# Attention scores from quadrants of 32 partitions: row groups in place of masked keys

### What is the reference?

```python
# plain attention (x: 8 x 512 x 128)
scores = einsum('bhqd,bhkd->bhqk', q, k) / sqrt(8)
out = einsum('bhqk,bhkd->bhqd', softmax(scores), v)
# attention with relative positions
p   = (pe @ wp).reshape(2 * S - 1, H, 8)       # pe: sines and cosines of the distance
ac  = einsum('bihd,bjhd->bhij', q, k)
bd  = einsum('bihd,phd->bhip', q, p)[:, :, i, i - j + S - 1]
att = softmax((ac + bd) / sqrt(8))
```

### What was edited?

The four heads of a group now lie in four quadrants of 32 partitions. In a quadrant, row 0 carries the maximum (in `qrep`) against a one (in `krep`), and three blocks of 8 rows carry the parts of q and k. A score matmul reads the 32 partitions of its head; the masked copies and GpSimd's work on them are gone. In a `max` tile with relative positions the position matmul comes first and the score matmul second. The rotation matmuls (`rot`) also read one quadrant. The transposed maxima are added to `qrep` by VectorE over 128 partitions, where ScalarE copied 32. A wait for `pv` is written for tiles in blocks of eight; the tiles keep their order (t, then h).

```diff
+PROBS = tuple((t, h) for t in range(TT) for h in range(HG))
...
-        put(16 * g - 27, "mask", g)
...
-                elif what == "mask":
-
-                    pool.wait_ge(pair_free, PAIR["rep", g, 0] + 1)
-                    settle()
-                    for h in range(HG):
-                        ins = pool.tensor_scalar(kmask[:, HG * (g % 3) + h, :], krep[:, :], headmask[:, h:h + 1],
-                                                 1.0, ALU.mult, ALU.mult)
-                    ins.then_inc(mask_ready, 1)
...
-                    act.activation(qrep[0:96, g % 3, :], pair[0:96, 0, :], ACT.Copy)
-                    act.activation(krep[0:96, :], pair[0:96, 1, :], ACT.Copy).then_inc(pair_free, 1)
+                    act.activation(qrep[:, g % 3, :], pair[:, 0, :], ACT.Copy)
+                    act.activation(krep[:, g % 3, :], pair[:, 1, :], ACT.Identity, bias=col(C_ONE)).then_inc(pair_free, 1)
...
-                        act.wait_ge(pv_done, i // 4 - NPROB // 4 + 1)
+                        act.wait_ge(pv_done, 2 * ((i - NPROB) // 8) + 2)
...
-                elif what == "shift":
-
-                    act.wait_ge(misc_full, MISC[step] + 1)
-                    act.activation(qrep[96:P, g % 3, :], misc[0:32, :], ACT.Copy).then_inc(misc_free, 1)
...
-                    head = HEADS_OF[g] * HG + n
-                    q = qrep[0:96, g % 3, :]
-                    pe.matmul(pair[:, 0, :], wpu[0:96, head, 0:P], q, start=True, stop=True)
-                    pe.matmul(pair[:, 1, :], wpu[0:96, head, 64:192], q, start=True, stop=True).then_inc(pair_full, 1)
+                    own = slice(32 * n, 32 * n + 32)
+                    w, q = wpu[own, HEADS_OF[g], :], qrep[own, g % 3, :]
+                    pe.matmul(pair[:, 0, :], w[:, 0:P], q, start=True, stop=True)
+                    pe.matmul(pair[:, 1, :], w[:, 64:192], q, start=True, stop=True).then_inc(pair_full, 1)
...
-                    ins = pe.matmul(ring1[:, r % 2, :], qrep[0:96, g % 3, t * P:(t + 1) * P],
-                                    kmask[0:96, HG * (g % 3) + h, :], start=True, stop=not rel(g))
+                    own = slice(32 * h, 32 * h + 32)
                     if rel(g):
-                        ins = pe.matmul(ring1[:, r % 2, :], u_hi[:, u_of(g), h, t * P:(t + 1) * P],
-                                        pos_hi[:, :], start=False, stop=True)
-                    ins.then_inc(ring1_full, 1)
+                        pe.matmul(ring1[:, r % 2, :], u_hi[:, u_of(g), h, t * P:(t + 1) * P], pos_hi[:, :],
+                                  start=True, stop=False)
+                    pe.matmul(ring1[:, r % 2, :], qrep[own, g % 3, t * P:(t + 1) * P], krep[own, g % 3, :],
+                              start=not rel(g), stop=True).then_inc(ring1_full, 1)
...
-                    t, h = n // HG, n % HG
+                    t, h = PROBS[n]
+                    own = slice(32 * h, 32 * h + 32)
...
-                    ins = pe.matmul(ring2[:, r % 2, :], kmask[:, HG * (g % 3) + h, at_keys], qrep[:, g % 3, :],
+                    ins = pe.matmul(ring2[:, r % 2, :], krep[own, g % 3, at_keys], qrep[own, g % 3, :],
                                     start=True, stop=not rel(g))
...
-                    pe.wait_ge(ring2_free, RING2["prob", g, HG * n + HG - 1] + 1)
+                    pe.wait_ge(ring2_free, RING2["prob", g, 8 * (n // 2) + 7] + 1)
...
+                elif what == "shift":
+                    misc_filled(step)
+                    dve.tensor_tensor(qrep[:, g % 3, :], qrep[:, g % 3, :].bitcast(F32), misc[:, :], ALU.add)\
+                        .then_inc(misc_free, 1)
```

More of the change, by code:

```diff
@@ L53 @@
 TILES1 = TOKENS // P + E1
-TABLES_PLACE = (16 + NPROB + 3 * HG + 3 + 8 + 1 + 4 + 1 + 2 + 1) * T + 2 * TT * 32
+TABLES_PLACE = (16 + NPROB + 3 + 3 + 8 + 4 + 1 + 2 + 1) * T + 2 * TT * P
 LAP_PLACE = 118 * P
@@ L204, in build @@
         ident = sb("ident", [P, P])
-        strip = sb("strip", [P, NG, 9, 32], F32R)
-        headmask = sb("headmask", [P, HG])
+        pick = sb("pick", [P, 4, NG, P], F32R)
         iota = sb("iota", [P, E0])
@@ L220, in build @@
         w_rt = sb("w_rt", [P, E1])
-        wpu = sb("wpu", [P, 4 * HG, 192], F32R)
+        wpu = sb("wpu", [P, NG, 192], F32R)
         cols = sb("cols", [P, 24])
@@ L241, in build @@
         pool_spare = sb("pool_spare", [P, 1])
-        (u_hi, u_lo, probs, kmask, qrep, q_hi, q_lo, k_hi, k_lo, krep, negmax, rot_a, rot_b, o_sb, on_tm, out_tm,
+        (u_hi, u_lo, probs, krep, qrep, q_hi, q_lo, k_hi, k_lo, negmax, rot_a, rot_b, o_sb, on_tm, out_tm,
          x_in, xn, z_tm, hT0, hT1, rden, src, x2_tm, xk, sg0, eqt, mask0, m8, i8, base0,
-         _, pm_f, pos_f, wpart, colrows,
+         _, pm_f, pos_f, colrows,
          keys, vals, gate_up, down_w, xinT, hT, key_t, y_tm, chosen, hop,
@@ L252, in build @@
             [("u_hi", [P, 2, HG, T], F32R), ("u_lo", [P, 2, HG, T], F32R),
-             ("probs", [P, NPROB, T], F32), ("kmask", [P, 3 * HG, T], F32R), ("qrep", [P, 3, T], F32R),
+             ("probs", [P, NPROB, T], F32), ("krep", [P, 3, T], F32R), ("qrep", [P, 3, T], F32R),
              ("q_hi", [P, 2, T], F32R), ("q_lo", [P, 2, T], F32R), ("k_hi", [P, 2, T], F32R),
-             ("k_lo", [P, 2, T], F32R), ("krep", [P, T], F32), ("negmax", [P, 2, TT, 32], F32),
+             ("k_lo", [P, 2, T], F32R), ("negmax", [P, 2, TT, HG, 32], F32),
              ("rot_a", [P, 2, T], F32), ("rot_b", [P, 2, T], F32), ("o_sb", [P, T], F32),
@@ L262, in build @@
              ("m8", [P, TT, 8], F32), ("i8", [P, TT, 8], U32), ("base0", [P, TT, E0], F32)],
-            [("prep_place", [P, 8, T], F32), ("pm_f", [P, P], F32), ("pos_f", [P, T], F32), ("wpart", [P, NG, 192], F32),
+            [("prep_place", [P, 8, T], F32), ("pm_f", [P, P], F32), ("pos_f", [P, T], F32),
              ("colrows", [16, P], F32)],
@@ L312, in build @@
         bias_read = sem("bias_read")
-        wpu_ready = sem("wpu_ready")
         act_prep = sem("act_prep")
@@ L335, in build @@
         hi_ready = sem("hi_ready")
-        mask_ready = sem("mask_ready")
         usum_ready = sem("usum_ready")
@@ L412, in build @@
         out_stored = sem("out_stored")
-        (C_BQ, C_BK, C_GA, C_BA, C_G1, C_B1, C_BQK, C_GM0, C_GM1, C_BE0, C_BE1, C_LW, C_LB, C_Z, C_LN5, C_HALF, C_S1, C_S2) = range(18)
+        (C_BQ, C_BK, C_GA, C_BA, C_G1, C_B1, C_BQK, C_GM0, C_GM1, C_BE0, C_BE1, C_LW, C_LB, C_Z, C_LN5, C_HALF, C_S1, C_S2, C_ONE) = range(19)
         R_BV, R_BO, R_G2, R_B2 = range(4)
@@ L448, in up_turn @@
             return 6 * r + j
-        ACT_FIRST = ((ident[:, :], io["eye"]), (pm_f[:, :], io["wp"]), (headmask[:, :], io["headmask"]),
+        ACT_FIRST = ((ident[:, :], io["eye"]), (pm_f[:, :], io["wp"]),
                      (w_att[:, 1, 0:P], io["wq"]), (w_att[:, 1, P:2 * P], io["wk"]))
@@ L454, in build @@
                      (rows[:, R_BO, :], io["b_out"].partition_broadcast(P)))
-        SP_LOADS = ((krep[96:P, :], io["ones_rows"]), (pos_f[:, :], io["pos"]), (cos_t[:, :], io["cos"]))
+        SP_LOADS = ((pos_f[:, :], io["pos"]), (cos_t[:, :], io["cos"]))
         LATE_LOADS = ((w_o[:, 0, :], io["w_out"]), (w_o[:, 1, :], io["wo"]),
@@ L598, in _ @@
             pool.memset(vext[:, :, :, :, :], 0.0).then_inc(pool_prep, 1)
-            pool.memset(negmax[:, :, :, :], 0.0).then_inc(pool_prep, 1)
+            pool.memset(negmax[:, :, :, :, :], 0.0).then_inc(pool_prep, 1)
             pool.memset(cums[:, 0, :], 0.0).then_inc(pool_prep, 1)
@@ L619, in _ @@
                     power(NORM[step], 2 * TT)
-                    if g == 0:
-                        pool.wait_ge(first_loaded, N_FIRST * 16)
-                        pool.wait_ge(act_prep, 3)
-                        for h in range(HG):
-                            ins = pool.tensor_scalar(wpu[:, :, :].rearrange("p (g h) c -> p g h c", h=HG)[:, :, h, :], wpart[:, :, :],
-                                                     headmask[:, h:h + 1], 1.0, ALU.mult, ALU.mult)
-                        ins.then_inc(wpu_ready, 1)
                 elif what == "ln2_stats" and n == 2:
                     power(NORM[step], TT)
-                elif what == "mask":
-                    pool.wait_ge(pair_free, PAIR["rep", g, 0] + 1)
-                    settle()
-                    for h in range(HG):
-                        ins = pool.tensor_scalar(kmask[:, HG * (g % 3) + h, :], krep[:, :], headmask[:, h:h + 1],
-                                                 1.0, ALU.mult, ALU.mult)
-                    ins.then_inc(mask_ready, 1)
                 elif what == "rot":
@@ L726, in _ @@
             part = ring1[:, 0, :].rearrange("p (g c) -> p g c", g=NG)
-            act.activation(wpart[:, :, 0:P], part, ACT.Copy).then_inc(act_prep, 1)
-            act.activation(wpart[:, :, P:192], part[:, :, 0:64], ACT.Copy).then_inc(act_prep, 1)
+            act.activation(wpu[:, :, 0:P], part, ACT.Copy).then_inc(act_prep, 1)
```

(50 more changed lines are left out.)

### Where does the old version spend its time?

How to read it: one execution, slowest core, us unless ns; L and a number is a source line. 1 busy time by engine, 2 the same in 40 slices (tenths; PEclk the granted TensorE clock), 3 DMA queues, 4 the chain that set the end, 5 groups by cost and what they waited for, 6 DMA issues and landing times.

```text
span 2176.7 us, 29137 instructions
## 1 busy us (share of the span) xinstructions
PE 1895.7 (87%) x9518; PEld 1248.9 (57%) x9518; DVE 1353.0 (62%) x2827; ACT 1127.2 (52%) x1956; POOL 939.6 (43%) x1115
## 2 busy tenths in 40 slices
PE   4999899999989998999899999989996794777584
PEld 2665576556656655665566556656663783444353
DVE  5556756675676567656855675666644345888643
ACT  1454555555555555554555555555555342888721
POOL 4332445254433544352535154433623346777224
PEclk9999999999999999999999999999998796888787
DMA  1000000000000000000000000000022772111033
GB/s 47 1 1 6 1 7 12 8 3 11 8 6 3 11 13 1 6 12 9 1 8 12 7 3 11 8 0 4 10 67 77 212 204 81 48 48 47 16 79 108
DMA packets 89711, 66.11 MB, mean 30 GB/s; under 512 B 11405, under 2 KB 81818, under 8 KB 89562
## 3 DMA queue, kind: packets, MB, share of 16 engines
q1 hardware_dynamic: 71866, 39.11, 6.4%
q0 software_dynamic: 10496, 21.58, 3.3%
q10 hardware_dynamic: 7200, 3.54, 0.6%
HBM read 35.67 MB, written 28.53 MB: 29 GB/s over the span
## 4 chain that ended last, share of the span: by engine, by line
PE 62%; DVE 15%; POOL 9%; issue 6%; SPq 4%; ACT 2%; DMA 2%; POOLq 0%; DVEq 0%; ACTq 0%
PE ring L1011 10%; PE acc L1051 10%; PE ring L1034 8%; PE ring L1038 5%; PE ring L1039 5%; PE ring L1040 5%; POOL yg L691 5%; DVE negmax L1478 4%; PE ring L1014 3%; DVE rot_a L1469 2%; DVE rot_b L1470 2%; PE misc L949 2%; SPq L518 2%; POOL xs L698 1%; PE misc L956 1%
## 5 line engine op out<-in xcount | busy, mean ns | idle before, releaser
L1478 DVE TENSOR_REDUCE negmax<-ring 128x1 f32<-128x512 f32 x1024 | 693.6, 687 | 444.9 <-PE ring L1011 250.1
L752 ACT ACTIVATE probs<-ring 128x512 f32<-128x512 f32 x1024 | 604.0, 597 | 609.9 <-PE ring L1040 408.7
L1011 PE MATMUL ring<-kmask,qrep 96*128 96x512 f32 x1024 | 456.0, 445 | 74.0 <-DVE negmax L1478 72.3
L1034 PE MATMUL ring<-qrep,kmask 128*128 128x512 f32 x1024 | 417.5, 408 | 10.5 <-ACT probs L752 8.8
L1011 PEld LDWEIGHTS ring<-kmask,qrep 96*128 96x128 f32 x1024 | 194.0, 189 | 284.8 <-DVE negmax L1478 156.0
L594 POOL TENSOR_TENSOR pool_spare<-neghalf 128x1 f32<-128x1 f32 x64 | 12.4, 194 | 585.4 <-ACT krep L745 583.1
L640 POOL TENSOR_TENSOR rot_a<-rot_a,rot_b 128x512 f32<-128x512 f32 x128 | 163.7, 1279 | 211.5 <-DVE rot_b L1470 211.0
L1051 PE MATMUL acc<-probs,vext 128*9 128x512 f32 x2048 | 250.6, 608 | 0.0
L1034 PEld LDWEIGHTS ring<-qrep,kmask 128*128 128x128 f32 x1024 | 195.6, 191 | 66.7 <-ACT qrep L761 14.8
L645 POOL TENSOR_TENSOR u_lo<-rot_a,u_hi 128x512 fp32r<-128x512 f32 x128 | 165.7, 1294 | 99.0 <-ACT u_hi L757 99.0
L1014 PE MATMUL ring<-pos_hi,u_hi 128*128 128x512 f32 x512 | 203.9, 398 | 0.0
(11 more groups left out here) (307 smaller groups left out, 2763.8 us busy)
## 6 DMA issues: line engine op xcount, KB each, us to landing
ys<-y_tm SPq DMA_DIRECT2D x40, 256.0 KB, 2.6
zin<-xs SPq DMA_DIRECT2D x120, 64.0 KB, 2.1
zin<-xs SPq DMA_DIRECT2D x40, 66.0 KB, 1.9
zin<-xs ACTq DMA_DIRECT2D x40, 64.0 KB, 2.4
xs<-zeros SPq DMA_DIRECT2D x33, 64.0 KB, 1.6
x_in<-in_x SPq DMA_DIRECT2D x8, 256.0 KB, 2.8
xs<-xk,slots POOLq DMA_INDIRECT x128, 2.3
yg<-ys,slots POOLq DMA_INDIRECT x128, 2.6
```

What stands on the lines that cost most here:

```text
L752: act.activation(probs[:, i % NPROB, :], ring2[:, i % 2, :], ACT.Exp, scale=float(HD) ** -0.5).then_inc(ring2_free, 1)
L1011: ins = pe.matmul(ring1[:, r % 2, :], qrep[0:96, g % 3, t * P:(t + 1) * P], kmask[0:96, HG * (g % 3) + h, :], start=True, stop=not rel(g))
L1034: ins = pe.matmul(ring2[:, r % 2, :], kmask[:, HG * (g % 3) + h, at_keys], qrep[:, g % 3, :], start=True, stop=not rel(g))
L1478: dve.tensor_reduce(negmax[:, g % 2, t, h:h + 1], ring1[:, r % 2, :], AX.X, ALU.max, negate=True).then_inc(ring1_free, 1)
```

### How fast was the old version?

| | |
|---|---|
| time, median of 3 runs | 2172.53 us (2171.01 to 2173.28) |
| profiled execution: time, span | 2178.49 us, 2176.7 us |
| mean granted TensorE clock (share of full speed) | 0.947 |
| TensorE busy | 1895.7 us (87%) |
| VectorE busy | 1353.0 us (62%) |
| ScalarE busy | 1127.2 us (52%) |
| GpSimd busy | 939.6 us (43%) |
| 300 to 490 us: TensorE, VectorE, ScalarE, GpSimd busy | 178.35, 127.53, 103.69, 85.30 of 190 us |

### What did the forecast say?

TensorE was taken to bound the first attention. From 2172.5 us, 116 us for slots (shape changes less overlap) plus 20 for rotations, less 26 hidden by VectorE's pace, made 110 more: about 2282 us, between 2070 and 2370.

### Faster or slower?

The kernel now needs 16.6% more time.

The changed kernel takes 2536.7 us (median of 4 runs, 2527.65 to 2541.20) against 2172.9 us before: a ratio of 1.166, interval 1.162 to 1.171. It is slower, as forecast, but by 364 us and not by 110, and the time lies outside the range.

A forecast was written before the change was run, and what follows sets the result against it.

The forecast's parts named there:

- TensorE's stream decides: First attention: TensorE bounds it, busy 178 of 190 us in a stretch in its middle, so its stream sets the time.
- GpSimd's and VectorE's share of the change is off the path: First attention: the work GpSimd loses, and most of what VectorE gains, does not count; TensorE waited only 72 us for row maxima.
- 20 by the rotations alone: Rotation matmuls: 64 need their own change of array shape, at 0.31 us each, adding 20 us.
- Going into 32 rows and back costs 0.31 us a pair: Attention slots: changing array shape into 32 rows and back adds 0.31 us in each of 896 slots.
- Score matmuls in different quadrants overlap, in three of four slots: Attention slots: neighbouring `max` and `prob` score matmuls run side by side when quadrants differ, saving 0.18 us a slot.
- Net 116 us for the slots: 896 attention slots: cost of shape changes less the overlap's saving, 0.13 us each, 116 us more in all.
- 26 off where VectorE paces: Attention stretches where VectorE sets the pace: part of the added TensorE time hides, so 26 us come off.
- 0.13 was forecast: Each of 896 attention slots: net added time in us, 0.31 for shape changes less 0.18 for overlap.
- one in eight: Share of slots where both groups are plain; VectorE's 687 ns a tile sets the pace there, and nothing is won.
- The stream runs at 0.24 us for a matmul of 512 columns: TensorE in the attention: 0.24 us for a 512-column matmul, the pace used for pricing; the change keeps the number of matmuls.

### Why was the prediction right in direction and wrong in size?

The main cause of the outcome is the granted clock of TensorE. A slot holds one tile of the second pass and one of the first. With 32-row score matmuls only in the slots whose second-pass tile is plain, the clock falls in those stretches: 526 us of the attention run at the lower of the two levels, 1.2 GHz, against 20 us with 128-row matmuls there, and the kernel takes 204 us longer. At full clock these slots cost only 5 to 20 us more, so about 190 of the 364 us lost are the clock's (an estimate). The changes of array shape cost most of the rest: with 32-row score matmuls only in the other slots, the kernel took 110 us longer at an unchanged clock. The layout, the rotations and VectorE's addition cost 25 us, and some 22 us are assigned to no part.

- *TensorE's stream decides; GpSimd's and VectorE's share of the change is off the path.* Right as far as it was tried; GpSimd's part was not tried alone. With 128-row score matmuls put back and all the rest kept, the kernel took 2200 us; the layout, VectorE's addition and the rotations in quadrants make up 25 us together, for which the forecast had 20 by the rotations alone.
- *Going into 32 rows and back costs 0.31 us a pair.* Right in kind, too low in size. In the timeline after, a matmul in a new shape starts 0.42 us behind the one before it, where the pace is 0.24: 0.18 for one change, 0.36 for a pair, against the 0.24 that an overlap saves. The Trainium skill ("TensorEngine Tiling (Array Packing)", Key Properties) says that changing the tiling mode drains TensorE; the trace agrees with those 0.18 us, for row tiles too.
- *Score matmuls in different quadrants overlap, in three of four slots.* Right: at full clock 520 of 599 such pairs start within 0.02 us of each other; in one quadrant they start 0.34 us apart where the first stands right behind a change of shape.
- *Net 116 us for the slots, 20 for the rotations, 26 off where VectorE paces: 110 us.* Too low even at full clock, but not enough to miss the range (2070 to 2370 us). Compared with the same slots before, those at full clock account for about 175 us (an estimate), which alone would have made some 2350 us. The slots whose second-pass tile has positions cost 0.23 us more beside a plain first-pass tile and 0.39 beside one with positions, where 0.13 was forecast; plain ones beside positions cost 0.14 more; the all-plain ones, in which nothing was to be won, became 0.09 cheaper. The counts were off as well: 168 of 1004 slots are all plain, not one in eight, and the kernel has 128 rotations, of which the forecast priced 64; no run prices a rotation alone. The 26 us are worked out from no row.
- *The stream runs at 0.24 us for a matmul of 512 columns.* This is the step that failed. The pace was taken as a constant, read where the clock stood at 1.00, and every term was priced with it; no term asked whether the change would leave the clock where it was. It goes from 0.99 to 0.86 over the attention, with 538 us at half clock against 31. That these microseconds are a cause and not only a sign shows in two runs. With 128-row matmuls of no use added in the plain stretches, 660 in all, the kernel took 2524 us and not more than the 2537 of the changed kernel: the half-clock time fell to 153 us, and gave back what the added work cost, about 150 us. And with quadrants in the plain stretches alone, the slots at full clock cost nearly what they cost with 128 rows, and the kernel still lost 204 us. The direction did not hang on the clock: the price of the shapes alone makes the kernel slower.

The page "TensorE: Matmul & The Clock Gate" of the Trainium skill ("A second HAM failure mode: psum-queue depth-cycling") tells of a kernel in which TensorE idles briefly between groups of matmuls often enough for its clock to swing between the two levels. The trace agrees on the swings, but not on idling as their reason: the clock fell 56 times in the attention, against 8 before, and yet TensorE was idle in 56 of 1964 us, against 91 of 1611 before. All but one of these falls lie in slots whose second-pass tile is plain; the clock came back 35 times in such slots and 22 times in slots with positions.

What stays open: whether it is the fewer rows of a score matmul or the gaps at each change of shape that bring the clock down; the change brings both. Two readings point different ways. Of the 56 falls, 30 lie in all-plain slots, where one 32-row score matmul follows another without a change of shape. And with the two matmuls of a first-pass tile in the other order, the same matmuls with the same rows, the granted clock over the whole execution was between 0.79 and 0.82, against 0.84 to 0.86.

### What carries over to other kernels?

Before a dense stream on TensorE is made sparser (here by 32-row matmuls in place of 128-row ones, with changes of array shape around them), ask what the clock will do: stretches that cost about the same at full clock lost 204 us here, because the clock fell in them. Count the changes of shape in the order in which the matmuls are issued, and keep matmuls of one shape together; a single pair of small matmuls between large ones did not pay for the way in and out (0.36 us against 0.24 saved). Read the granted clock of the stretch before and after, ahead of any slot by slot account. And compare the same slots: those that keep the clock are not a fair sample of their kind.

### What did the runs show of the hardware that was not expected?

- The clock fell more often in the kernel whose TensorE idled less: 56 times with 56 us idle in the attention, against 8 times with 91 us.
- Work added to TensorE can be free: 660 more matmuls of 128 rows and 512 columns left the time at 2524 us against 2537, since the clock over the attention rose from 0.86 to 0.96.
- Within one accumulation the order of two matmuls is worth much: with the score matmul ahead of the position matmul in the first pass the kernel took 2781 us against 2537.
- The losses of two disjoint parts of the slots nearly add up, although the clock carries over from one stretch to the next (with quadrants in the plain stretches alone, 97 us at half clock lie in slots with positions): 110 and 204 us alone, 314 in sum, against 337 us with quadrants in both.
